# Cross attention with 16 heads: value products in fours, maxima spread over DRAM, prologue and last phase in another order

**Trace summary.** One profiled execution on the slowest core, in us unless ns is written; L12 is line 12 of the kernel. 1 busy time (PEld: TensorE's weight loads), 2 busy tenths in 40 slices (PEclk: granted clock), 3 DMA queues, 4 the chain that ended last, 5 costly groups with the idle time before them and its releaser, 6 DMA issues.

```text
span 510.5 us, 6807 instructions
## 1 busy us (share of the span) xinstructions
PE 459.9 (90%) x2560; PEld 266.7 (52%) x2560; DVE 298.2 (58%) x354; ACT 339.6 (67%) x413; POOL 378.5 (74%) x239
## 2 busy tenths in 40 slices
PE   4978788999999999999999999999999999898432
PEld 4744445555555655555655555565556565434122
DVE  3654645757566665757565657757576756632034
ACT  3346565877768586877768676868687677867500
POOL 4504755889687887897888878888879786988931
PEclk9989999999999999999999999999999999998855
DMA  8300100000010101000100001000100000000011
GB/s 275 127 10 0 42 0 3 21 12 22 7 46 0 32 1 32 22 10 22 33 21 4 29 1 51 1 28 4 32 21 12 2 10 1 10 1 10 1 51 41
DMA packets 14799, 13.40 MB, mean 26 GB/s; under 512 B 1072, under 2 KB 13744, under 8 KB 14768
## 3 DMA queue, kind: packets, MB, share of 16 engines
q1 hardware_dynamic: 14768, 12.98, 8.1%
HBM read 11.93 MB, written 1.05 MB: 25 GB/s over the span
## 4 chain that ended last, share of the span: by engine, by line
PE 80%; DVE 7%; POOL 6%; ACT 3%; issue 2%; DMA 1%; POOLq 0%; SPq 0%; DVEq 0%; ACTq 0%
PE heads L508 20%; PE st L495 17%; PE pair L468 10%; PE single L424 9%; PE single L448 9%; PE pair L424 5%; PE pair L529 4%; POOL ksum L330 4%; PE single L517 3%; DVE negrow L779 2%; DVE piece L761 2%; PE pair L481 1%; DVE den L784 1%; ACT probs L643 1%; DMA y<-in_x 1%
## 5 line engine op out<-in xcount | busy, mean ns | idle before, releaser
L330 POOL TENSOR_TENSOR ksum<-ksum,probs 128x1024 f32<-128x1024 f32 x96 | 229.3, 2388 | 53.9 <-ACT probs L643 48.8
L761 DVE TENSOR_REDUCE piece<-pair 128x2 f32<-128x1024 f32 x120 | 147.1, 1226 | 112.0 <-PE pair L468 112.0
L643 ACT ACTIVATE probs<-st 128x1024 f32<-128x1024 f32 x128 | 124.8, 1024 | 60.6 <-PE st L495 60.5
L508 PE MATMUL heads<-probs,v 128*64 128x512 f32 x512 | 125.8, 612 | 3.4 <-ACT probs L643 3.4
L661 ACT ACTIVATE st<-seed 128x1024 f32<-128x1024 f32 x128 | 127.6, 1026 | 0.1
L468 PE MATMUL pair<-k_hi,q_hi 64*128 64x512 f32 x240 | 59.2, 486 | 11.1 <-DVE piece L761 7.0
L468 PEld LDWEIGHTS pair<-k_hi,q_hi 64*128 64x128 f32 x240 | 23.4, 184 | 77.9 <-issue 43.1
L508 PEld LDWEIGHTS heads<-probs,v 128*64 128x64 f32 x512 | 31.0, 136 | 58.0 <-issue 47.9
L784 DVE RECIPROCAL den<-den 128x128 f32<-128x128 f32 x64 | 57.5, 926 | 1.9 <-ACT den L632 1.9
L495 PE MATMUL st<-q_hi,k_hi 64*128 64x512 f32 x256 | 54.0, 415 | 1.0 <-ACT st L661 1.0
L330 POOL TENSOR_TENSOR ksum<-probs 128x1024 f32<-128x1024 f32 x16 | 38.5, 2404 | 21.7 <-ACT probs L643 21.7
(11 more groups left out here) (106 smaller groups left out, 635.2 us busy)
## 6 DMA issues: line engine op xcount, KB each, us to landing
wqk_raw<-in_L_xattn_W_qs SPq DMA_DIRECT2D x16, 128.0 KB, 2.1
wqk_raw<-in_L_xattn_W_ks SPq DMA_DIRECT2D x16, 128.0 KB, 2.4
ctx_raw<-in_ctx SPq DMA_DIRECT2D x4, 512.0 KB, 7.4
wv_raw<-in_L_xattn_W_vs SPq DMA_DIRECT2D x8, 256.0 KB, 3.1
wo_raw<-in_L_xattn_fc_w SPq DMA_DIRECT2D x16, 128.0 KB, 2.1
y<-in_x SPq DMA_DIRECT2D x2, 512.0 KB, 6.1
out<-y SPq DMA_DIRECT2D x2, 512.0 KB, 2.8
fcb_row<-in_L_xattn_fc_b SPq DMA_DIRECT2D x1, 128.0 KB, 7.7
```

The costliest lines, as they stand in the source:

```text
L330: eng.tensor_tensor(ksum[n % 2][:, :, :], left[:, :, :], probs[c % 4][:, :, :], ALU.add).then_inc(ksum_done, 1)
L508: last = nc.tensor.matmul(heads[head * DH:(head + 1) * DH, :], v[n // 2 % 2][:, kt, at:at + DH], probs[c % 4][:, head, :], start=(kt == 0) ...
L643: nc.scalar.activation(probs[c % 4][:, :, :], st[c % 2][:, :].rearrange("p (h q) -> p h q", h=2), ACT.Exp).then_inc(exp_done, 1)
L761: nc.vector.tensor_reduce(piece[n % 2][:, half, :, qt], sweep_banks(s)[:, :].rearrange("p (h k) -> p h k", h=2), AX.X, ALU.max, negate=Tru ...
```

**Starting point.**

- median of 3 runs: 512.56 us (512.34 to 512.66)
- the profiled execution: 512.34 us, span 510.5 us
- busy: TensorE, VectorE, ScalarE, GpSimd: 90%, 58%, 67%, 74%
- mean granted clock of TensorE: 0.965
- TensorE busy in the window 230 to 284 us: 53.80 of 54.00 us
- GpSimd, ScalarE, VectorE busy there: 44.42, 41.33, 34.86 us
- value products at the same place of two phases in a row, start: 227.85 us, 255.61 us
- chain that ended last: PE, DVE, POOL: 80%, 7%, 6%

**Task.**

```python
# x (2, 512, 256), ctx (2, 1024, 256); 16 heads of 64
qh = (x @ W_qs).reshape(B, 512, 16, 64)
kh = (ctx @ W_ks).reshape(B, 1024, 16, 64)
vh = (ctx @ W_vs).reshape(B, 1024, 16, 64)
attn = softmax(einsum('bqhd,bkhd->bhqk', qh, kh) / 8)
out = einsum('bhqk,bkhd->bqhd', attn, vh).reshape(B, 512, 1024) @ fc_w + fc_b
r = out + x
mu, var = mean(r), mean((r - mu)**2)         # along the last axis
result = (r - mu) * rsqrt(var + 1e-5) * ln_g + ln_b
```

**Modification.**

`times_v` is called for key tiles 0 to 3 behind the second run of scores of a phase and for 4 to 7 behind the fourth. The maxima of a phase are stored to DRAM as a row of 1,024 values, element by element, and loaded back into `seed` broadcast to all 128 partitions; the transpose, mask and product stay for phase 0's first two key tiles alone, where the product writes `st` itself. The sweeps run ahead by three extra ones and not five. The two `k` projections, the two `v` projections and the output products have other places in a phase. In the prologue ScalarE's queue issues the loads of x and of the first half of ctx, and the second head pair's last `k` projection moves into phase 0. In the last phase VectorE adds up the exponentials, reads the denominators from PSUM, and everything from the reciprocals to the store of the result is done for one token tile at a time.

```diff
-EXTRA = 5
+EXTRA = 3
...
+    order = [(("turn", 0, g), (g % 3,)) for g in range(QT)]
+    order += [(("q", 0), (1,)), (("turn", 0, 4), (2,)), (("turn", 0, 5), (0,))]
+    order += [(("k", 0, 0), HEADS), (("k", 0, 1), (2,))]
+    order += [(("v", 0, j), (j % 2,)) for j in range(QT)]
+    order += [(("q", 1), (2,)), (("max", 0), (0,)), (("k", 1, 0), (1,))]
+        runs = [sweeps_of(RUNS * n + r) for r in range(RUNS)]
+        pairs = [[(("sweep", s), PAIR) for s in sweeps] for sweeps in runs]
+        order += pairs[0][:2]
+        if n == 0:
+            order += [(("k", 1, 1), SINGLE)]
+        if prepares(n):
+            order += [(("q", n + 2), (0,) if n == 0 else SINGLE), (("k", n + 2, 0), (1,) if n == 0 else (0,))]
+        if turns_second(n):
+            order += [(("turn", 1, 2 * (n - 1)), (1,))]
+        if prepares(n):
+            order += [(("k", n + 2, 1), SINGLE)]
+        order += pairs[0][2:] + pairs[1][:2]
+        if n:
+            order += [(("den", n - 1), SINGLE)]
+        order += pairs[1][2:] + pairs[2][:2]
+        if values_of(n):
+            order += [(("v", values_of(n), 2 * (n % 2)), SINGLE)]
+        if turns_second(n):
+            order += [(("turn", 1, 2 * (n - 1) + 1), (0,))]
+        if values_of(n):
+            order += [(("v", values_of(n), 2 * (n % 2) + 1), (1,))]
+        if n >= 2:
+            order += [(("out", n - 2, 0), (0,)), (("out", n - 2, 1), SINGLE)]
+        order += pairs[2][2:] + pairs[3]
+    order += [(("out", LAST - 1, 0), (0,)), (("out", LAST - 1, 1), (1,)), (("den", LAST), SINGLE)]
+    return order + [(("out", LAST, t), (t % 2,)) for t in range(QT)]
...
+            def spread_max(n):
+                eng.wait_ge(neg_done, n + 1)
+                eng.dma_start(maxima[n % 2].rearrange("(h t p) -> p h t", h=2, t=QT),
+                              negmax[:, :].bitcast(F32), allow_slow_non_contiguous=True).then_inc(max_stored, 16)
+                eng.wait_ge(max_stored, 16 * (n + 1))
+                eng.dma_start(seed[n % 2][:, :, :].rearrange("p h q -> p (h q)"),
+                              maxima[n % 2].rearrange("(a n) -> a n", a=1).broadcast_to([P, 2 * LQ])) \
+                    .then_inc(seed_in, 16)
+
...
             load_wqk(0)
-            load_x(0)
-            load_ctx(0, 0)
             load_ctx(0, 1)
             load_wv(0)
             row(fcb_row, fc_b).then_inc(fcb_in, 16)
             load_wo(0)
+            for n in range(1, 3):
+                eng.wait_ge(wqk_split, n)
+                load_wqk(n)
             load_x(1)
             load_ctx(1, 0)
             load_ctx(1, 1)
             row(g_row, ln_g).then_inc(gb_in, 16)
             row(b_row, ln_b).then_inc(gb_in, 16)
-            for n in range(1, 3):
-                eng.wait_ge(wqk_split, n)
-                load_wqk(n)
+            spread_max(0)
             for n in range(PHASES):
...
+                if n + 1 < PHASES:
+                    spread_max(n + 1)
...
+            def begin_scores(c):
+                eng.wait_ge(piece_done, FIRST)
+                eng.wait_ge(ones_set, 2)
+                eng.wait_ge(negrow_done, 1)
                 for head in range(2):
-                    last = nc.tensor.matmul(to[:, head * 512:(head + 1) * 512], half_ones[head][:, :],
-                                            negrow[:, :, :].rearrange("p t c -> p (t c)"), start=True, stop=True)
-                last.then_inc(aux_done, 1)
+                    rows = slice(head * DH, (head + 1) * DH)
+                    nc.tensor.matmul(st_bank(c, head), ones_r[rows, :],
+                                     negrow[rows, :, :].rearrange("p t c -> p (t c)"),
+                                     start=True, stop=False, skip_group_check=True)
 
             def scores(c):
                 n, kt = divmod(c, KT)
                 if kt == 0:
                     eng.wait_ge(qk_lo, 3 * n + 3)
-                eng.wait_ge(seeded, c + 1)
+                if c < 2:
+                    begin_scores(c)
+                else:
+                    eng.wait_ge(seeded, c - 1)
...
-            for g in range(TURNS):
+            for g in range(QT):
                 turn(0, g)
             project_q(0)
+            turn(0, 4)
+            turn(0, 5)
             project_k(0, 0)
             project_k(0, 1)
-            sweep(0)
-            sweep(1)
-            project_v(0, 0)
-            sweep(2)
-            project_v(0, 1)
-            sweep(3)
-            project_v(0, 2)
-            sweep(4)
-            project_v(0, 3)
-            sweep(5)
+            for j in range(QT):
+                sweep(2 * j)
+                sweep(2 * j + 1)
+                project_v(0, j)
             project_q(1)
-            sweep(6)
+            max_rows(0)
             project_k(1, 0)
-            sweep(7)
-            project_k(1, 1)
-            max_rows(0)
-            eng.wait_ge(ones_set, 3)
-            spread_max(0)
+            def run(n, r):
+                c = KT * n + 2 * r
+                sweeps = sweeps_of(RUNS * n + r)
+                for s in sweeps[:1]:
+                    sweep(s)
+                scores(c)
+                scores(c + 1)
+                for s in sweeps[1:2]:
+                    sweep(s)
             for n in range(PHASES):
-                for g in range(BLOCKS):
-                    c = KT * n + 2 * g
-                    sweeps = sweeps_of(BLOCKS * n + g)
-                    sweep(sweeps[0])
-                    scores(c)
-                    scores(c + 1)
-                    sweep(sweeps[1])
-                    if g == 0 and prepares(n):
-                        project_q(n + 2)
-                        project_k(n + 2, 0)
-                    if g in (1, 3) and values_of(n):
-                        project_v(values_of(n), 2 * (n % 2) + g // 2)
-                    if g == 2 and prepares(n):
-                        project_k(n + 2, 1)
-                    if g == turn_group(n):
-                        max_rows(n + 1)
-                    if g == 1 and n >= 2:
-                        project_out(n - 2, 0)
-                        project_out(n - 2, 1)
-                    if g == spread_group(n):
-                        spread_max(n + 1)
-                    if g == 3 and turns_second(n):
-                        turn(1, 2 * (n - 1))
-                        turn(1, 2 * (n - 1) + 1)
-                    times_v(c)
-                    times_v(c + 1)
-                    if g == 0 and n:
-                        denominators(n - 1)
-                    for s in sweeps[2:]:
-                        sweep(s)
-            project_out(PHASES - 2, 0)
-            project_out(PHASES - 2, 1)
-            denominators(PHASES - 1)
-            project_out(PHASES - 1, 0)
-            project_out(PHASES - 1, 1)
+                run(n, 0)
+                if n == 0:
+                    project_k(1, 1)
+                if prepares(n):
+                    project_q(n + 2)
+                    project_k(n + 2, 0)
+                if turns_second(n):
+                    turn(1, 2 * (n - 1))
+                if prepares(n):
+                    project_k(n + 2, 1)
+                for s in sweeps_of(RUNS * n)[2:]:
+                    sweep(s)
+                run(n, 1)
+                for kt in range(4):
+                    times_v(KT * n + kt)
+                if n:
+                    denominators(n - 1)
+                for s in sweeps_of(RUNS * n + 1)[2:]:
+                    sweep(s)
+                run(n, 2)
+                if values_of(n):
+                    project_v(values_of(n), 2 * (n % 2))
+                if turns_second(n):
+                    turn(1, 2 * (n - 1) + 1)
+                if values_of(n):
+                    project_v(values_of(n), 2 * (n % 2) + 1)
+                if n >= 2:
+                    project_out(n - 2, 0)
+                    project_out(n - 2, 1)
+                for s in sweeps_of(RUNS * n + 2)[2:]:
+                    sweep(s)
+                run(n, 3)
+                for kt in range(4, KT):
+                    times_v(KT * n + kt)
+            project_out(LAST - 1, 0)
+            project_out(LAST - 1, 1)
+            denominators(LAST)
+            for t in range(QT):
+                project_out_last(t)
...
+            eng.dma_start(y[:, 0:QT, :], x[0].rearrange("(p t) d -> p t d", t=QT)).then_inc(x_in[0], 16)
+            eng.dma_start(ctx_raw[:, 0:QT, :], ctx_in[0].rearrange("(p t) d -> p t d", t=KT)[:, 0:QT, :]) \
+                .then_inc(ctx_loaded[0], 16)
+            for g in range(QT):
                 turn_hi(0, g)
             q_hi(0)
+            turn_hi(0, 4)
+            turn_hi(0, 5)
             k_hi(0, 0)
             k_hi(0, 1)
             for j in range(QT):
                 keep_v(0, j)
             q_hi(1)
             k_hi(1, 0)
             for n in range(PHASES):
                 c = KT * n
+                exps(c)
+                exps(c + 1)
                 if n:
```

(182 more changed lines are left out.)

232 lines of the change are left out of this document (83 added, 149 removed).

**After the run.** The kernel now needs 19.5% more time.

The changed kernel takes 612.88 us (median of 4 runs, 611.66 to 613.68); the kernel before, on the same chips, 512.61 us (4 runs, 512.34 to 514.32). The ratio is 1.195, 95% interval 1.191 to 1.198: a fifth slower, where 480 us was forecast.

The account below looks back on a forecast made before the run. The prediction took the matmul engine (TensorE) to bound the middle of the kernel: 512.6 less 15 (full phases), 4 (front) and 15 (end) gives 478.6 us, with some stalls 480. The range was 469 to 494 us.

Parts of the forecast that it names:

- its sentence on the other side: Maxima's store and broadcast load before the next seed: at 12 us or more, 2.5 to 3 us lost in each of 15 phases.
- the rival: Maxima's round trip over DRAM misses the next phase's first seed: 514 to 522 us; chance of slower 0.04.
- A full phase: Middle of the kernel: work leaving TensorE's order wins 1.2 us in each of 13 full phases, 15 us.
- the product: In a full phase, the product that spreads the maxima leaves TensorE, which it holds for 0.58 us.
- the transpose: In a full phase, transpose of the maxima and the wait for masked rows go: some 0.3 us.
- the grouping of v: In a full phase, v for four key tiles at a time halves changes between kinds of product: estimated 0.3 us.
- The front: Before phase 0's first scores: copy and seed leave the chain, more v work lies ahead of it; 4 us won.
- The end: After the last exponential: VectorE makes the adds, output goes by quarter tiles; some 22 of 38 us kept, 15 us won.
- the exponential at 471.97: End of the kernel before: taken as the start of the last exponential, with the run lasting to 510.5 us.
- VectorE's adds: At the end, idle VectorE makes GpSimd's last adds in about 1.1 us.
- The sum without stalls: Whole kernel: 512.6 less 15, 4 and 15 gives 478.6 us, before some stalls.

**Why the prediction was wrong.**

**The main cause.** The change sends the next phase's softmax maxima over DRAM, and the store writes them as 1,024 pieces of 4 bytes. It lands 9.6 us after its issue (median of 16), and the load that broadcasts them takes another 5.5 us. In one phase, read from the trace of the change, the way from the join of the maxima to the seed lasts 16.4 us (268.57 to 284.97), while TensorE has work for 11.5 us (to 280.09). It stood 6.08 us, and the next scores then took 1.1 us more at the lower clock (2.70 for 1.58 us). A full phase lasts 34 to 36 us instead of 27.75. With the store alone written in 128 pieces of 32 bytes it landed in 1.8 us, the phase lasted 26.6 us and the kernel took 484.6 us: 128 us less than the change, and 28 us less than before. Of the 129 us between the two spans TensorE stands still for 98 (141.7 for 44.0 us); the other 31 us it works longer at the same 2,517 matmuls (470.0 for 438.7 us), with a mean granted clock of 0.88 instead of 0.975. So the low clock behind the gaps is about a quarter of the loss. In that run the maxima reach the seed in another order of tokens than the scores have; it shows what the slow store costs, and is not yet a kernel with the right order.

**Where the difference lies.** Start of the first score product of three phases, end of the last exponential, and end of the span, in us:

```
                        before    change    change, 32-byte pieces
scores of phase 0        35.81     31.74     30.23
scores of phase 1        70.30     77.94     63.22
scores of phase 15      457.59    564.83    436.25
last exponential ends   477.97    585.98    456.54
end                     510.5     611.7     482.7
```

Against the kernel before, the change loses 7.6 us up to the scores of phase 1 (phase 0's own store takes 11.3 us, and the seed is there at 43.4), loses 99.6 us in the 14 phases from there to phase 15, and wins 6.1 us in phase 15 and behind it. With the short store these are 7.1, 14.3 and 6.5 us, all won.

**The step that failed.** The prediction took it for granted that store and load land in the 9 us that it gave them, and left a longer way to its sentence on the other side, at 12 us and a few per cent. There was no row for such a store: the kernel before has none, its only stores are of 512 KB, its weight loads of 128 KB took a median of 2.1 to 2.4 us, and the prediction had no number of its own for 4 KB in 4-byte pieces. The limit itself was nearly right. It was given as 9 us from the join to the next phase's first seed; ScalarE was ready for that seed at 276.98, 8.4 us behind the join, and TensorE could have spared it until 278.9, which is 1.19 us (the writing of the first seed) ahead of the end of its work, so 10.3 us. The way took 16.4 us; 16.4 less 10.3 is 6.1, and TensorE's wait was 6.08. So the rival named the mechanism, and both its chance (0.04) and its size were wrong: it counted 12 us of way, and nothing for the clock and for phase 0. By its own figures, 2.5 to 3 us in 15 phases on 480 us, it should also have read 517 to 525 us and not 514 to 522.

**The other terms.** A full phase was to win 1.2 us: with the short store, and so without the wait, it is 26.6 instead of 27.75 us, so 1.15; how that divides between the product, the transpose and the grouping of v no run shows. The front was to win 4 us: the first scores came at 31.74 for 35.81, and with the short store 7.1 us were won up to the scores of phase 1.

The end was to win 15 us, and this term was mis-sized by half: it won 6 to 7. The prediction took the exponential at 471.97 for the last to start. It is the last on the chain only; in the kernel before the exponentials go on until 477.97:

```profile
476.03 1.94 ACT L643 ACTIVATE probs<-st 128x1024 f32<-128x1024 f32 x2 [0.26 <-PE st L495]
```

The exponentials that answer to 471.97 start at 580.03 in the change, so the rest lasts 31.7 us where 38.5 were before and 22 were kept. VectorE's adds were estimated at 1.1 us and took 1.22 (median of 6, one took 2.1). The output products of the phase before came 4.9 us after the last value products, when GpSimd had split the weights.

The sum without stalls was 478.6 us, and the run with the short store gave 484.6: 3 us more won in front and some 8.5 less at the end. That the two come within 6 us of each other is in part luck. The one new latency was not priced at all.

**The order and the traffic are not the cause.** With all transfers kept, but every phase seeded with phase 0's maxima, so that none waits for its own, the kernel took 496.8 us, and only 12 us above the run with the short store stay. With the whole computation done and the join one run earlier it took 502.2 us, 2% under the kernel before, with a store as slow (8.8 us): where it is hidden, a full phase lasts the same 26.6 us. What it still costs, 19 us against the short store, is all in phases 0 and 1. Issuing the store 1.6 us sooner, ahead of a weight load for which the queue had to wait, gave 591.2 us.

**The pieces and their price.** With the eight values of a partition kept together, a store makes 896 packets fewer (1,024 less 128). The Trainium skill, page "DMA: Bandwidth & Descriptors", section "Rules for kernel authors", says that a non-contiguous last dimension becomes one descriptor per element and should be rearranged to be contiguous; the trace agrees. The same page, section "Anatomy of one DMA", gives about 2 us of fixed cost for a transfer issued from GpSimd, mostly the wait for the confirmed write. The store of 32-byte pieces, issued from the sync queue, took 1.8 us and is near it; the store of 4-byte pieces took 9.6 us, and by this case that is the price of the pieces. Fewer pieces were also longer ones in these runs, so whether the number or the length sets the price is not shown.

**What stays open.** A kernel with the short store and the right order of tokens was not run, nor the short store together with the earlier join. Whether spreading the maxima on TensorE again, at a better place, would beat the way over DRAM was not shown. With the transpose behind the third run of scores of a phase and the product behind the fourth the kernel took 530.9 us, 28.7 us of it in waits that this placement made.

**What to carry to other kernels.**

When a change puts a round trip over DRAM between two dependent steps, write down two numbers first: its length, from a transfer in pieces as small and not from the bytes alone, and the work that the bounding engine still has when it begins. Here they were 16.4 and 11.5 us, and the 5 us between them and the 1.2 us for writing the first seed, paid once a phase and followed by a lower clock, outweighed every gain of the change.

If the way is too long there are two remedies, and both worked: shorter by fewer and longer pieces (484.6 us, with the tokens of the seed left in another order), or begun earlier (502.2 us, the whole computation). Look too at what the issuing queue must wait for ahead of the store.

A rival that you can name but have no row for deserves its own estimate before it gets a chance of 4%.

When you compare two kernels stage by stage, take marks that lie at the same place of the order in both. The products for the denominators look like good marks, but the change moves them from behind two key tiles of a phase to behind four; the first scores of a phase stay where they were.

**What the runs showed of the hardware.**

A store of the same 4 KB from 128 partitions to DRAM landed in 9.6 us as 1,024 pieces of 4 bytes, 4.0 us as 512 pieces of 8 bytes and 1.8 us as 128 pieces of 32 bytes (medians of 16). It is not linear: going from 1,024 to 512 pieces saves 5.6 us, from 512 to 128 another 2.2. The number of pieces and their length change together here. The 4-byte stores of phases 0 and 1 were the slowest of their 16, 11.3 and 11.0 us; why is not shown.

The broadcast load of 4 KB to 512 KB took 4.0 us (median) behind the 32-byte store and 5.5 us behind the 4-byte store. The weight loads issued right behind it took 5.4 us for 128 KB with it ahead of them, 3.7 us in the run with the short store, and 2.4 us in the run where phases 1 to 15 had no such load.
